# Four activation tiles transposed and split by TensorE and ScalarE instead of VectorE and GpSimd, and the low parts of two weight tiles likewise

### Which function is being tuned?

```
def _L0_cond_ref(x, weight, scale_log, codebook, lora_A, lora_B):
    GROUP, LORA_ALPHA, LORA_RANK = 128, 32.0, 64
    O, I = weight.shape                                   # 1024, 1024
    lora_delta = lora_B @ lora_A * (LORA_ALPHA / LORA_RANK)
    cb = codebook / jnp.clip(jnp.max(jnp.abs(codebook)), 1e-08)      # 8 codes
    scale = jnp.exp(scale_log)                            # one per row and group
    wg = (weight + lora_delta).reshape(O, I // GROUP, GROUP)
    normalized = wg / scale
    thresholds = (cb[:-1] + cb[1:]) * 0.5
    idx = jnp.searchsorted(thresholds, normalized, side='left')
    quantized = cb[idx]
    w = jax.lax.stop_gradient(quantized - normalized) + normalized
    w_eff = (w * scale).reshape(O, I) + lora_delta
    return x @ w_eff.T

x = x + _L0_cond_ref(x, ...)                              # x: (8, 256, 1024) float32
```

### What does the change do?

Tiles 0, 1, 12 and 13 (`BY_PE`) are loaded with the token on the partition, in pieces of 128 B at the destination. TensorE transposes each half of such a tile into a PSUM bank, ScalarE copies the high part out, TensorE adds minus the high part (a product with the negated identity) to the same bank, and ScalarE copies the rest out as the low part. The low parts of weight tiles 0 and 1 are made in the same way. The orders of work on TensorE, ScalarE, VectorE and GpSimd are rearranged: the evacuation of cell (0,1) comes after the second weight tile is finished, and `low_rank(2)` after cell (0,3). Five instead of four activation tiles are loaded ahead of the second weight tile.

```
+    BY_PE = (0, 1, 12, 13)
+    BY_DVE = tuple(n for n in range(NX) if n not in BY_PE)
...
             def load_x(n):
-                if n >= XRING:
-                    sp.wait_ge(s_xT, n - XRING + 1)
+                before = n - XRING
+                if before in BY_DVE:
+                    sp.wait_ge(s_xT, turned_before(before + 1)[0])
+                if before in BY_PE:
+                    sp.wait_ge(s_pT, 2 * turned_before(before + 1)[1])
                 for a in range(NA):
+                    if n in BY_PE:
+                        to = x_slot(n).rearrange("p t i -> p (t i)").rearrange("p (k a d) -> p a k d", a=NA, d=Q)
+                        sp.dma_start(to[:, a, :, :], xn[n, a]).then_inc(s_x[n % XRING], 16)
...
+            def subtract_wh(j, h):
+                pe.wait_ge(s_minus, 1)
+                pe.wait_ge(s_wh, 2 * j + h + 1)
+                nc.tensor.matmul(acc[:, BANK_W, :], minus[:, :], wh[:, j % 2, KH * h:KH * (h + 1), :],
+                                 start=False, stop=True, skip_group_check=True).then_inc(s_wd, 1)
+
+            def turn_x(n, h):
+                u = 2 * BY_PE.index(n) + h
+                pe.wait_ge(s_x[n % XRING], 16 * NA * (n // XRING + 1))
...
+                if u >= 2:
+
+                    pe.wait_ge(s_pl, u - 1)
+                src = x_slot(n).rearrange("p t i -> p (t i)")
+                for k in range(KH):
+                    last = nc.tensor.matmul(acc[:, x_half_bank(n, h), P * k:P * (k + 1)],
+                                            src[:, P * (KH * h + k):P * (KH * h + k + 1)], ident[:, :],
+                                            start=k == 0, stop=k == KH - 1, is_transpose=True)
+                last.then_inc(s_pT, 1)
+
+            def subtract_xh(n, h):
+                pe.wait_ge(s_minus, 1)
+                pe.wait_ge(s_ph, 2 * BY_PE.index(n) + h + 1)
+                nc.tensor.matmul(acc[:, x_half_bank(n, h), :], minus[:, :], xh[:, KH * h:KH * (h + 1), P * n:P * (n + 1)],
+                                 start=False, stop=True, skip_group_check=True).then_inc(s_pd, 1)
...
             low_rank_first(0)
+            for h in range(2):
+                turn_x(0, h)
             low_rank_first(1)
+            for h in range(2):
+                subtract_xh(0, h)
+            for h in range(2):
+                turn_x(1, h)
+            for h in range(2):
+                subtract_xh(1, h)
             turn_weight(0, 0)
+            subtract_wh(0, 0)
...
                     cell_half(j, c, 0)
...
+                    if j == 0 and c == 2:
+                        for h in range(2):
+                            turn_x(12, h)
...
                     cell_half(j, c, 1)
-                    if c == 0 and j + 2 < NJ:
...
+                    if j == 0 and c == 2:
+                        for h in range(2):
+                            subtract_xh(12, h)
+                        for h in range(2):
+                            turn_x(13, h)
+                        for h in range(2):
+                            subtract_xh(13, h)
+                    if j == 0 and c == NC - 1:
+                        subtract_wh(1, 1)
+
+                        pe.wait_ge(s_pl, 2 * len(BY_PE))
+                        pe.wait_ge(s_al, 1)
+                        pe.wait_ge(s_bl, 2)
+                        low_rank(2)
...
+            LATE = (7, 8, 9, 10, 11, 14, 15)
             for k in range(TH):
-                mask(1, k)
-                x_hi(7 + k)
-            x_hi(NX - 2)
-            x_hi(NX - 1)
-            for j in range(1, NJ):
+                if k >= 1:
+                    mask(1, k)
+                x_hi(LATE[k])
+                if k == 4:
+                    for h in range(2):
+                        x_high(12, h)
+                if k == 5:
+                    for h in range(2):
+                        x_low(12, h)
+            for h in range(2):
+                x_high(13, h)
+            for h in range(2):
+                x_low(13, h)
+            for h in range(2):
+                w_hi(1, h)
+                w_low(1, h)
...
-            x_turn(6)
-            x_turn(7)
-            w_lo(0, 1)
+            LATE = (7, 8, 9, 10, 11, 14, 15)
             for k in range(TH):
+                x_turn(LATE[k])
                 for h in range(2):
                     pick(1, k, h)
-                x_turn(8 + k)
                 if k == 3:
                     evacuate(0, 0)
+            for h in range(2):
+                finish(1, h)
             evacuate(0, 1)
-            x_turn(NX - 1)
-            for h in range(2):
-                finish(1, h)
             evacuate(0, 2)
```

More of the change, by code:

```diff
@@ L49, in cond_residual_kernel @@
     xt = x.rearrange("a b i -> (a b) i").rearrange("(n t b) (a j) -> n a b t j", t=NA, b=Q, a=NA)
+    xn = x.rearrange("a b i -> (a b) i").rearrange("(n p) (a k d) -> n a p k d", p=P, a=NA, d=Q)
     wt = weight.rearrange("(q j b) i -> j q b i", q=NA, b=Q)
@@ L75, in cond_residual_kernel @@
         ident = sb("ident", [P, P])
+        minus = sb("minus", [P, P], F32R)
         logs = sb("logs", [P, NJ, G])
@@ L112, in cond_residual_kernel @@
         s_xT, s_xh, s_xl = sem("x_transposed"), sem("xh_ready"), sem("xl_ready")
+        s_minus, s_pT, s_ph = sem("minus_identity_ready"), sem("x_half_transposed"), sem("x_half_high_ready")
+        s_pd, s_pl, s_wd = sem("x_half_high_subtracted"), sem("x_half_low_ready"), sem("wh_subtracted")
         s_main, s_evac = sem("cell_summed"), sem("cell_turned")
@@ L132, in v_half, with turned_before, x_half_bank @@
             return v[:, j % 2, KH * P * h:KH * P * (h + 1)].rearrange("p (k a d) -> p a k d", k=KH, a=NA)
+        def turned_before(n):
+            return len([t for t in BY_DVE if t < n]), len([t for t in BY_PE if t < n])
+        def x_half_bank(n, h):
+            return (h if n < XC else BANK_D + h)
         def low_rank_term(j):
@@ L142, in xT @@
         def xT(n):
-            return osb[:, 2 + n % 2, :, :].rearrange("p t e -> p (t e)")
+            return osb[:, 2 + BY_DVE.index(n) % 2, :, :].rearrange("p t e -> p (t e)")
         def picks_before(j, k, h):
@@ L181, in load_x @@
             def load_x(n):
-                if n >= XRING:
-                    sp.wait_ge(s_xT, n - XRING + 1)
-                for a in range(NA):
-                    sp.dma_start(x_slot(n)[Q * a:Q * (a + 1), :, :], xt[n, a]).then_inc(s_x[n % XRING], 16)
+                before = n - XRING
[3 more added lines that the diff above has]
+                    sp.wait_ge(s_pT, 2 * turned_before(before + 1)[1])
+                for a in range(NA):
+                    if n in BY_PE:
+                        to = x_slot(n).rearrange("p t i -> p (t i)").rearrange("p (k a d) -> p a k d", a=NA, d=Q)
+                        sp.dma_start(to[:, a, :, :], xn[n, a]).then_inc(s_x[n % XRING], 16)
+                    else:
+                        sp.dma_start(x_slot(n)[Q * a:Q * (a + 1), :, :], xt[n, a]).then_inc(s_x[n % XRING], 16)
             def store(j, c):
@@ L197, in _ @@
             load_w(0)
-            for n in range(4):
+            for n in range(5):
                 load_x(n)
             load_w(1)
-            for n in range(4, 10):
+            for n in range(5, 10):
                 load_x(n)
@@ L251, in turn_weight @@
                 for k in range(KH):
-                    last = nc.tensor.transpose(acc[:, BANK_W, P * k:P * (k + 1)], v[:, j % 2, P * (KH * h + k):P * (KH * h + k + 1)], ident[:, :])
+                    last = nc.tensor.matmul(acc[:, BANK_W, P * k:P * (k + 1)],
+                                            v[:, j % 2, P * (KH * h + k):P * (KH * h + k + 1)], ident[:, :],
+                                            start=k == 0, stop=k == KH - 1, is_transpose=True)
                 last.then_inc(s_wT, 1)
+            def subtract_wh(j, h):
[6 more added lines that the diff above has]
+                pe.wait_ge(s_x[n % XRING], 16 * NA * (n // XRING + 1))
+                if n < XC:
+                    pe.wait_ge(s_bh, NJ // JB)
+                else:
+                    pe.wait_ge(s_sum, 2)
+                if u >= 2:
[4 more added lines that the diff above has]
+                                            src[:, P * (KH * h + k):P * (KH * h + k + 1)], ident[:, :],
+                                            start=k == 0, stop=k == KH - 1, is_transpose=True)
+                last.then_inc(s_pT, 1)
[4 more added lines that the diff above has]
+                                 start=False, stop=True, skip_group_check=True).then_inc(s_pd, 1)
             def cell_half(j, c, h):
@@ L258, in cell_half @@
                     pe.wait_ge(s_evac, n - 1)
-                if h == 0 and n == 0:
-                    pe.wait_ge(s_bh, NJ // JB)
                 if h == 0 and j == 0:
-                    pe.wait_ge(s_xl, XC * (c + 1))
+                    by_dve, by_pe = turned_before(XC * (c + 1))
+                    pe.wait_ge(s_xl, by_dve)
```

(122 more changed lines are left out.)

### Where does the old version spend its time?

The page is one execution under the profiler, slowest core; times in us unless marked ns, Lnnn a source line. Parts: engine busy times, 40 slices in busy tenths (PEclk is TensorE's granted clock), DMA queues, the critical chain, the costliest instruction groups (busy, mean ns, idle before and its releaser), DMA issues.

```text
span 240.6 us, 2595 instructions
## 1 busy us (share of the span) xinstructions
PE 205.3 (85%) x896; PEld 165.3 (69%) x896; DVE 151.3 (63%) x255; ACT 95.5 (40%) x104; POOL 66.9 (28%) x41
## 2 busy tenths in 40 slices
PE   0770181986699999999999999999999999999993
PEld 0410160765488888888888888888888888888893
DVE  0988876999917855775577557764866488521110
ACT  3659536885416603650464046405530453000000
POOL 1079969899960004000400040004000300000000
PEclk9999997797979999999999999999999999999999
DMA  5990886999100444523004446320044440000455
GB/s 127 225 201 20 211 211 174 238 228 218 30 3 1 87 87 89 111 65 87 3 0 87 87 90 110 97 55 0 4 87 87 87 90 0 0 0 20 96 119 116
DMA packets 47100, 21.96 MB, mean 91 GB/s; under 512 B 37744, under 2 KB 45936, under 8 KB 47088
## 3 DMA queue, kind: packets, MB, share of 16 engines
q1 hardware_dynamic: 44768, 21.51, 40.0%
q10 hardware_dynamic: 2320, 0.30, 0.8%
HBM read 13.41 MB, written 8.39 MB: 91 GB/s over the span
## 4 chain that ended last, share of the span: by engine, by line
PE 73%; POOL 8%; DVE 8%; issue 4%; DMA 3%; ACT 1%; SPq 1%; DVEq 0%; POOLq 0%
PE acc L268 22%; PE acc L270 21%; PE acc L269 21%; POOL xl L614 6%; DVE v L480 3%; DVE osb L462 3%; PE acc L252 2%; DMA un<-in_L_cond_lora_A_dram 2%; PE acc L231 2%; DMA un<-in_L_cond_weight_dram 1%; POOL at L633 1%; PE acc L241 1%; PE acc L240 1%; ACT xh L318 1%; PE acc L284 1%
## 5 line engine op out<-in xcount | busy, mean ns | idle before, releaser
L268 PE MATMUL acc<-xh,wh 128*128 128x512 f32 x248 | 101.4, 409 | 11.3 <-DVE wl L497 7.0
L269 PE MATMUL acc<-xl,wh 128*128 128x512 f32 x248 | 99.1, 399 | 0.0
L270 PE MATMUL acc<-xh,wl 128*128 128x512 f32 x248 | 98.9, 399 | 0.0
L480 DVE COPY_PREDICATED v<-masks,acc 128x512 f32<-128x512 int32 x112 | 74.2, 722 | 1.8 <-ACT masks L327 1.1
L336 ACT ACTIVATE masks<-un,nthr 128x1024 f32<-128x1024 f32 x49 | 55.8, 1152 | 24.9 <-DVE v L480 23.8
L268 PEld LDWEIGHTS acc<-xh,wh 128*128 128x128 f32 x248 | 48.3, 195 | 22.2 <-issue 8.2
L270 PEld LDWEIGHTS acc<-xh,wl 128*128 128x128 f32 x248 | 48.1, 194 | 10.6
L269 PEld LDWEIGHTS acc<-xl,wh 128*128 128x128 f32 x248 | 48.5, 195 | 9.7
L515 DVE STREAM_TRANSPOSE osb<-acc 128x512 f32<-128x512 f32 x31 | 22.2, 715 | 51.8 <-PE acc L270 51.7
L608 POOL TENSOR_TENSOR un<-un,rscale 128x1024 f32<-128x1024 f32 x7 | 13.3, 1899 | 103.9 <-DVE un L470 103.9
L614 POOL TENSOR_TENSOR xl<-osb,xh 128x1024 fp32r<-128x1024 f32 x16 | 37.9, 2388 | 3.9 <-ACT xh L318 3.6
(11 more groups left out here) (58 smaller groups left out, 75.1 us busy)
## 6 DMA issues: line engine op xcount, KB each, us to landing
out_dram<-osb SPq DMA_DIRECT2D x60, 128.0 KB, 2.5
xraw<-in_x_dram SPq DMA_DIRECT2D x44, 128.0 KB, 3.6
un<-in_L_cond_weight_dram SPq DMA_DIRECT2D x32, 128.0 KB, 3.3
osb<-in_x_dram SPq DMA_DIRECT2D x20, 128.0 KB, 3.5
un<-in_L_cond_lora_A_dram SPq DMA_DIRECT2D x2, 256.0 KB, 4.3
v<-in_L_cond_lora_B_dram SPq DMA_DIRECT2D x4, 64.0 KB, 2.6
out_dram<-osb SPq DMA_DIRECT2D x4, 64.0 KB, 2.0
out_dram<-osb ACTq DMA_DIRECT2D x4, 64.0 KB, 2.2
```

What stands on the lines that cost most here:

```text
L268: nc.tensor.matmul(acc[:, n % 2, :], wh[:, j % 2, k, :], xh[:, k, toks], start=k == 0, stop=False)
L269: nc.tensor.matmul(acc[:, n % 2, :], wh[:, j % 2, k, :], xl[:, k, toks], start=False, stop=False)
L270: last = nc.tensor.matmul(acc[:, n % 2, :], wl[:, j % 2, k, :], xh[:, k, toks], start=False, stop=k == KT - 1)
L480: nc.vector.copy_predicated(v_half(j, h), m.bitcast(I32), codes[:, k + 1, j, :, h].unsqueeze(2).unsqueeze(3) .to_broadcast([P, NA, KH, Q]) ...
```

### How long did it take before?

| what | value |
|---|---|
| median of 3 runs | 242.74 us |
| profiled execution: its own time | 242.38 us |
| its span | 240.6 us |
| PE busy | 205.3 us (85%) |
| DVE busy | 151.3 us (63%) |
| ACT busy | 95.5 us (40%) |
| POOL busy | 66.9 us (28%) |
| PE, busy in 52 to 60 us, granted clock | 5.36 of 8 us, 0.79 |
| PE, busy in 60 to 70 us, granted clock | 7.59 of 10 us, 0.83 |
| PE, busy in 80 to 120 us, granted clock | 40.00 of 40 us, 1.00 |
| POOL busy in 36 to 44, 44 to 52, 52 to 60 us | 7.82, 7.27, 7.41 of 8 us |
| DVE busy in the same stretches | 6.19, 7.95, 7.96 of 8 us |
| ACT busy in the same stretches | 5.62, 6.39, 5.29 of 8 us |

### What happened to the run time?

Slower: a run takes 4.5% more time than it did.

The changed kernel took 253.09 us (median of 4, 253.02 to 254.65) against 242.53 us of the kernel before beside it (240.51 to 243.16): ratio 1.0446, 95% interval 1.041 to 1.0483, 10.6 us more. The range of the prediction ended at 252.5.

A forecast was written before the change was run, and what follows sets the result against it. The start of cell (0,3) plus TensorE's work after it sets the end: 242.7 + 4.3 (later start) + 2.0 (work behind) = 249.0 us. Predicted 248.8 us, range 243.0 to 252.5.

The forecast's parts named there:

- the end is set by the start of cell (0,3): TensorE never waits again from that start, 66.2 us before the change, so the end is that plus its later work.
- term of the sum: Whole kernel: 242.7 before, 4.3 for the later cell (0,3), 2.0 behind it, together 249.0 us.
- GpSimd's first low parts move from 16.5 to about 26 us: At the start, the first masks stand behind ScalarE's new copies and a TensorE subtraction, so GpSimd starts later.
- tile 11 is ready at about 55 us: Before cell (0,2): despite four tiles, 9.5 us, taken from GpSimd, its late start leaves tile 11 hardly before 55.96.
- the turn of tile 12, behind the first half of cell (0,2): In cell (0,2): ScalarE's copy waits for this turn and blocks masks and picks; tile 15's refill waits too, some 4 us.
- the 2.8 and the 5.2 given for the fast and the slow clock: First half of cell (0,2): 12 TensorE matmuls, 2.8 us at 0.23 each or 5.2 at 0.43 after a pause.
- The forecast for the way from cell (0,2) to (0,3): Chain around tile 12, from tile 11 ready at 55 to cell (0,3) at 70.5 us, 15.5 us.
- 2.0 us come behind the start of cell (0,3): After that start: 0.9 for the moved low-rank product, 0.5 for two weight subtractions, about 0.6 for weight tile 2.
- the 0.6 us for a tight third weight tile: Behind cell (0,3): weight tile 2, the third, becomes tight and adds about 0.6 us.
- The way to the other side: GpSimd runs ahead, cells (0,2) by 50, (0,3) about 62, giving 240 us; chance of faster by over 0.3%: 0.12.
- the chain around tile 12: Turn, copies, masks, tile 15, tile 13's copies, picks and evacuation of cell (0,1) put cell (0,3) 4.3 us later.
- a choice between two clocks: The chain from 55 us ends at 67.5 at the fast TensorE clock, 73 at the slow; 70.5 was taken.

### Why the time was missed, and why the kernel is slower

The main cause of the 10.6 us: the work that TensorE and ScalarE took over for activation tiles 12 and 13 was put into the middle of ScalarE's masks for the second weight tile, with its steps behind the halves of a TensorE cell. (A cell is 24 matmuls of one weight tile with four activation tiles; (0,0) to (0,3) are those of the first weight tile, and (0,3) needs all 16 activation tiles.) With these two tiles given back to VectorE and GpSimd, and the order around them with them, the kernel took 247.86 us instead of 253.09, and the time between the starts of cells (0,2) and (0,3) fell from 15.94 to 10.25 us, its value before the change. That it is the order, and not the work or the loads, is shown by two kernels. With small pieces and all the work kept, but tile 12 split completely before cell (0,2), the kernel took 250.06 us and that stretch 11.92 us; up to 1.8 us of the shorter stretch can be a higher TensorE clock in that trace, but even the slowest execution, 250.77 us, is 2.2 us under the fastest of the changed kernel. With quick loads, and tile 12 turned early but its low part still behind the cell, the last tile was turned at 61.96, and yet ScalarE waited 3.81 us for TensorE's subtraction, VectorE 4.67 us for the mask behind it, and the stretch was 14.48 us.

The second cause is tiles 0 and 1 at the start: with them given back too, the kernel took 243.88 us, 4.0 less. The third is the weights' part, what was left then: 243.88 against 242.19 us of the kernel before beside it, 1.7 us. Set against the kernel before beside each, the three are 5.7, 3.2 and 1.7 us; the second and the third are good to about 1 us.

Point by point, as the prediction had it:

- That the end is set by the start of cell (0,3), the last of the first weight tile, plus TensorE's work behind it: held. In every trace here TensorE's waits behind that start are at most 0.8 us in all. One reading beside it was wrong: the turn at 58.9 us in the kernel before is that of tile 14; tile 15 was turned at 61.27. No term of the sum used it.
- That GpSimd's first low parts move from 16.5 to about 26 us: held, 25.87 us.
- **That tile 11 is ready at about 55 us, hardly before the 55.96 of the kernel before: this is the step that failed.** It was ready at 59.02, and cell (0,2) started at 59.12, 4.1 us behind the forecast. That is nearly all of the 4.3 us by which 253.1 lies above 248.8. From 25.87 to 59.02 GpSimd had 28.9 us of work; without a pause it would have ended at 54.8, the 55 of the forecast. It paused for 4.3 us, 2.4 of them in front of tile 4, which VectorE turned only at 33.81. The delay of the first weight tile reached it there. VectorE's picks began at 22.07 instead of 16.66 us. Behind them VectorE's small add on the diagonal was held up by GpSimd's subtraction and took 2.15 us; the same add took 0.39 in the kernel before. TensorE's turn of the weights, ScalarE's copy, a mask and a pick all waited for it, and tile 4 for them. The prediction had no term for that add, for the small pieces or for their issue. With pieces of 1 KB the add took 0.50 us, GpSimd went into tile 4 without a pause, and cell (0,2) started 2.0 us earlier; with TensorE's work on tiles 0 and 1 gone as well, it started at 54.79.
- That the turn of tile 12, behind the first half of cell (0,2), blocks the mask of threshold 5 and the refill for tile 15: held. ScalarE waited 7.56 us for that turn, and tile 15 landed 4.2 us after its buffer was released. The half cell took 4.35 us, between the 2.8 and the 5.2 given for the fast and the slow clock. The forecast for the way from cell (0,2) to (0,3) was 15.5 us, and it was 15.94.
- That 2.0 us come behind the start of cell (0,3): the sum held (1.9), one term did not. The low part of the second weight tile made TensorE wait 0.77 us; the 0.6 us for a tight third weight tile were not seen.
- The way to the other side, GpSimd running ahead so that cell (0,2) starts by 50 us, needs an undelayed start, and there was none. Even with tiles 0, 1, 12 and 13 all undone that cell started at 54.79.

So the sign and the chain around tile 12 were right, and the time up to cell (0,2) was not. That 15.94 lay so near to 15.5 is in part luck, as the 15.5 was a choice between two clocks.

What stays open: how much of the changed kernel's 15.94 us is the clock and how much the order, as no run has its order at the full clock; and how much of the late start of cell (0,2) the blocked add makes by itself. With 1 KB pieces cell (0,0) started 2.45 us earlier, 1.65 of them by the shorter add, but the picks ahead of it ended 0.8 us earlier too, and no run changes the add alone.

### What carries over to other kernels?

Work moved to an engine with idle time is not free if that engine runs a fixed order: ask for every moved step what it waits for, and what stands behind it in the queue. A back-and-forth between two engines (turn, copy, subtract, copy) is better done whole in one gap than spread over a run of work that others wait for: here that was worth 3.0 us (250.06 against 253.09). And a saving is to be followed to the chain that ends last: 9 us fewer on GpSimd brought nothing, since the tiles came to it later.

### What did the runs show of the hardware?

**An add of VectorE waits for GpSimd's.** The same add of 128x128 numbers, both inputs in SBUF, took 0.29 us each of the six times in the changed kernel when GpSimd was idle, and 0.36 to 2.24 us, over all traces here, beside its subtractions. From the timeline of the changed kernel:

```profile
25.87 4.67 POOL L740 TENSOR_TENSOR xl<-osb,xh 128x1024 fp32r<-128x1024 f32 x2 [1.72 <-ACT xh L400]
...
28.53 2.15 DVE L622 TENSOR_TENSOR v<-v,ident 128x128 f32<-128x128 f32 x1
...
71.28 2.36 POOL L740 TENSOR_TENSOR xl<-osb,xh 128x1024 fp32r<-128x1024 f32 x1 [1.60 <-ACT xh L400]
...
71.94 1.85 DVE L622 TENSOR_TENSOR v<-v,ident 128x128 f32<-128x128 f32 x1
```

The adds end at 30.68 and 73.79, GpSimd's subtractions at 30.54 and 73.64: 0.15 us after them both times. The other VectorE work of these stretches reads PSUM or has one input, and keeps its length beside GpSimd (the picks 0.7 us, the turns 1.25). In the kernel before, the add came near the end of a GpSimd operation, by luck of the timing, and took 0.39 and 0.73 us. In the changed kernel the first one stands on the chain to cell (0,0), the second on that to cell (0,3). The Trainium skill, SBUF — State Buffer, section Who interferes with whom, says that a VectorE instruction with two SBUF inputs contends with a GpSimd instruction that reads SBUF, and calls this an exclusive lock. The trace agrees: both adds ended only when GpSimd's operation had.

**Small pieces cost on both sides of the queue.** The eight issues for two tiles took 7.22 and 6.87 us in pieces of 128 B, and 3.75 and 4.44 us in pieces of 1 KB. Transfers at the start, of small and larger pieces mixed, ran at 182 GB/s with the DMA engines full. The Trainium skill, DMA: Bandwidth & Descriptors, section Specifications, asks for 512 B or more for the full rate. The runs fit it in direction: with 1 KB it was 221 GB/s at a share of 0.88.
